# A DLRM tower on one core: half-height diagonals, lookups from the bytes of the tables, ids spread early, gathers without pauses

## The chip, the cores and the metric

The kernel runs on one core of a Trainium2 chip. The metric is the time of one execution on the device in microseconds (us). The kernel before takes 266.44 us, the median of three runs from 266.31 to 266.97. One more execution was profiled; it took 265.84 us, and its span from the first to the last instruction is 264.1 us. All rows shown are of that one.

## What is computed

512 samples have 39 categorical fields each. Each field's id picks a row of 32 floats from its own table. Each pair of fields goes through a 32 x 32 matrix of its own and gives one number; the 741 numbers and 16 dense inputs go through three layers.

```python
e = jnp.stack([tbl_f[ids[:, f]] for f in range(39)], axis=1)      # 512 x 39 x 32, float32
p, q = e[:, ROW, :], e[:, COL, :]                                  # the 741 pairs i < j
z = jnp.einsum('bpc,apc,bpa->bp', p, w, q)
h = jnp.concatenate([z, dense_ctx], axis=1)                        # 757
h = jnp.maximum(h @ W_top1 + b_top1, 0.0)                          # 512
h = jnp.maximum(h @ W_top2 + b_top2, 0.0)                          # 256
y = h @ W_top3
```

## The kernel before

**Blocks.** Four fields make a block of 128 rows (4 x 32 features) by 512 samples. There are ten blocks J = 0 to 9, the last with three fields. They stand transposed in `eT[:, J, :]`. Blocks 3 and 5 to 9 are *gathered*; blocks 0, 1, 2 and 4 are *looked up*.

**Gathered blocks.** GpSimd (POOL) issues one indirect DMA per field and 128 samples (L368), 92 in all, and after nearly each a memset of a scrap tile, `pause` (L375), for which the next gather waits. TensorE (PE) transposes a block in four products (L528) into PSUM bank `side_ps`, and ScalarE (ACT) copies it to `eT` (L415).

**Looked-up blocks** (h = 0 to 3). Their 16 fields have tables of 1000 or 1250 rows, which lie in SBUF as 125 partitions times 8 or 10 slices (`NSLICE`). A product of one-hot vectors with a slice picks the row.
- *ids*: PE spreads the ids of four fields over 125 partitions (L503, four products into the banks 0 to 3 of `t_ps`), and ACT copies them as 16-bit floats, `ids_half[h]` (L398).
- *split* and *rest*: the float32 table is written as a sum of three bf16 parts. ACT makes a part (L405, *split*), and `table_rest` (L302) subtracts it from the table and later makes the third. VectorE (DVE) does that for h = 0 to 2, POOL for h = 3.
- *look*: per slice DVE compares the ids with the slice's row numbers (L461, `hot`, four buffers), and PE makes three parts x four fields = 12 products (L517), all into one bank.
- *keep*: ACT copies the bank to `eT` (L412).

**Quads.** A quad is a pair of blocks (J, I), I <= J. For I < J there are four tiles, one for each field r of block J: a product of 32 rows of `w_sb` with 32 rows of `eT[:, J]` gives 128 x 512 (L551). The four use four row groups of the array. For I = J, the diagonal, six pairs are left. They stand in two tiles of 128 rows (`DIAGONAL`), one product each. DVE multiplies two tiles at a time with `eT[:, I]` (L476): 100 multiplications. `t_ps` has room for three such pairs of tiles, `prod` for six. *sums*: PE adds the 32 features of each pair with the selector `sel` (L564), four tiles in four column groups, into `z_ps`; 32 tiles fill it, and ACT copies it to `z_sb` (L418). There are 55 quads and 190 tiles. Rows of `z_sb` that no pair takes get the 16 dense inputs by DMA, two at a time (`DENSE_ROWS`).

**Layers.** As soon as z blocks are there, *early* products of the first layer go to `side_ps` (L575); ACT keeps them (L427, L432), POOL adds them (L384). At the end: four products for the last z block (L583), four additions (L484), four ReLUs (L435), eight products of the second layer (L589, output by output), two ReLUs (L438), and two products for y (L594).

**Order.** `plan()` writes one list of steps, and each engine walks through it and does its own part, in order. The first 32 steps are written by hand: the three first lookups one after another, with quads 0 and 1 in between. In the loop over q a quad is followed by the sums of the quad two before, and one batch of two slices of lookup 3 goes behind each of the quads 4 to 8. SyncE (SP) issues all other loads at the start: ids, tables 0 to 2, weights of J = 0 to 2, table 3, the other weights, and the matrices of the layers.

```python
def w_tile(q, i):
    J, I, _ = QUADS[q]
    return W_BASE[J] + I + (i if I == J else 0)
```

## Time and profile before

| | |
|---|---|
| median of three runs | 266.44 us |
| profiled execution | 265.84 us |
| its span | 264.1 us |
| PE, weight loads, DVE, ACT, POOL busy | 213.4, 63.4, 152.5, 39.4, 140.0 us |
| mean granted TensorE clock | 0.922 |
| moved by DMA | 10.34 MB, nearly all before 30 us |

### The profile page before, as it was taken

How to read it: one execution, taken by the hardware profiler on the slowest of the kernel's cores; microseconds unless marked ns; L12 is line 12 of the kernel's file. 1: busy time of each engine (PE TensorE's matmuls, PEld its weight loads, DVE VectorE, ACT ScalarE, POOL GpSimd, SP SyncE). 2: the span in 40 equal slices, each digit the busy share in tenths (PEclk: the TensorE clock that was granted, in tenths of full speed). 3: DMA queues.
4: the chain of work that ended last, by engine and by line, in shares of the span. 5: the costliest groups of instructions: out<-in, count | busy, mean ns of one | idle time of the engine just before them, and what ended most of it. 6: DMA issues, size and time to landing. Idle time of an engine off the chain costs nothing.

```text
span 264.1 us, 3189 instructions
## 1 busy us (share of the span) xinstructions
PE 213.4 (81%) x1276; PEld 63.4 (24%) x1276; DVE 152.5 (58%) x146; ACT 39.4 (15%) x51; POOL 140.0 (53%) x199
## 2 busy tenths in 40 slices
PE   2097855796658699669968759999999899989896
PEld 1032211322112223122212122333232233222241
DVE  2628876565653578356643370589797655645330
ACT  4433840010000001000000101110000101000141
POOL 8889459988888888888888810000001012311100
PEclk9999999799965799956998865999999999999999
DMA  6999300000000000000000000000000000000000
GB/s 168 287 374 400 114 0 14 7 12 10 11 12 12 12 10 17 10 12 10 12 17 10 12 5 0 2 1 0 2 1 1 0 2 0 0 0 1 2 0 0
DMA packets 6681, 10.34 MB, mean 39 GB/s; under 512 B 1973, under 2 KB 4341, under 8 KB 6666
## 3 DMA queue, kind: packets, MB, share of 16 engines
q1 hardware_dynamic: 3722, 8.62, 10.0%
q0 software_dynamic: 2944, 1.51, 3.6%
q8 instruction: 10, 0.16, 0.3%
q14 instruction: 5, 0.04, 0.0%
HBM read 10.12 MB, written 0.00 MB: 38 GB/s over the span
## 4 chain that ended last, share of the span: by engine, by line
PE 71%; DVE 13%; issue 11%; ACT 2%; another core or an unknown queue 1%; POOL 1%; DVEq 0%; POOLq 0%
PE t_ps L551 30%; PE z_ps L564 18%; PE side_ps L575 8%; DVE hot L461 6%; DVE prod L476 5%; PE side_ps L517 4%; PE t_ps L589 3%; PE z_ps L517 2%; PE t_ps L517 2%; PE side_ps L528 2%; PE t_ps L583 1%; DVE tabs L302 1%; DVE part L302 1%; PE t_ps L503 1%
## 5 line engine op out<-in xcount | busy, mean ns | idle before, releaser
L476 DVE TENSOR_TENSOR prod<-t_ps,eT 128x1024 f32<-128x1024 f32 (+1 forms) x100 | 112.6, 1167 | 84.6 <-PE t_ps L551 60.1
L368 POOL DMA_INDIRECT gathered<-tbl,ids_sb x92 | 93.8, 1019 | 15.7 <-issue 15.2
L551 PE MATMUL t_ps<-eT,w_sb 32*128 32x512 f32 (+1 forms) x380 | 89.8, 685 | 12.7 <-issue 9.4
L564 PE MATMUL z_ps<-prod,sel 128*32 128x512 f32 x380 | 54.4, 631 | 1.2 <-DVE prod L476 1.2
L384 POOL TENSOR_TENSOR tabs<-tabs 128x512 f32<-128x512 f32 x8 | 10.1, 1268 | 84.8 <-ACT tabs L432 84.8
L551 PEld LDWEIGHTS t_ps<-eT,w_sb 32*128 32x128 f32 (+1 forms) x380 | 28.0, 197 | 71.7 <-issue 55.7
L461 DVE TENSOR_SCALAR hot<-ids_half,row_of 125x2048 bf16<-125x2048 f16 x34 | 29.4, 914 | 0.3 <-PE t_ps L517 0.3
L375 POOL MEMSET pause<- 128x256 f32 x86 | 29.1, 339 | 0.1
L575 PE MATMUL side_ps<-z_sb,w_sb 128*128 128x512 f32 x40 | 22.9, 691 | 1.4 <-ACT eT L415 1.4
L517 PE MATMUL t_ps<-hot,part 125*32 125x512 bf16 x192 | 14.6, 447 | 9.8 <-DVE part L302 7.0
L517 PE MATMUL side_ps<-hot,part 125*32 125x512 bf16 x120 | 10.1, 472 | 10.9 <-DVE hot L461 8.5
L564 PEld LDWEIGHTS z_ps<-prod,sel 128*32 128x32 f32 x380 | 8.2, 110 | 38.8 <-issue 25.4
L517 PE MATMUL z_ps<-hot,part 125*32 125x512 bf16 x96 | 7.3, 461 | 7.8 <-DVE hot L461 7.6
L415 ACT ACTIVATE eT<-side_ps 128x512 f32<-128x512 f32 (+1 forms) x6 | 3.6, 596 | 48.5 <-PE side_ps L528 48.5
L575 PEld LDWEIGHTS side_ps<-z_sb,w_sb 128*128 128x128 f32 x40 | 7.5, 206 | 13.3 <-issue 11.2
L432 ACT ACTIVATE tabs<-side_ps 128x512 f32<-128x512 f32 x8 | 4.8, 597 | 37.8 <-PE side_ps L575 37.8
L302 DVE TENSOR_TENSOR tabs<-tabs,part 125x1024 f32<-125x1024 f32 x3 | 3.7, 1225 | 10.9 <-issue 6.0
L405 ACT ACTIVATE part<-tabs 125x1024 bf16<-125x1024 f32 (+1 forms) x8 | 8.9, 1107 | 6.6 <-POOL tabs L302 2.7
L503 PE MATMUL t_ps<-ids,spread 16*125 16x512 f16 x16 | 6.0, 513 | 4.0 <-DVE spread L447 4.0
L517 PEld LDWEIGHTS t_ps<-hot,part 125*32 125x32 bf16 x192 | 4.5, 107 | 19.9 <-DVE part L302 7.8
L398 ACT ACTIVATE ids_half<-t_ps 125x2048 f16<-125x2048 f32 x4 | 7.5, 1872 | 11.8 <-issue 6.5
L418 ACT ACTIVATE z_sb<-z_ps 128x512 f32<-128x512 f32 x6 | 3.6, 597 | 32.0 <-PE z_ps L564 17.1
(37 smaller groups left out, 59.7 us busy)
## 6 DMA issues: line engine op xcount, KB each, us to landing
w_sb<-w SPq DMA_DIRECT2D x1, 1536.0 KB
gathered<-tbl,ids_sb POOLq DMA_INDIRECT x92
tabs<-hot SPq DMA_DIRECT2D x3, 448.0 KB
w_sb<-wst SPq DMA_DIRECT2D x2, 640.0 KB, 13.0
w_sb<-wst SPq DMA_DIRECT2D x1, 576.0 KB
tabs<-hot SPq DMA_DIRECT2D x1, 560.0 KB
w_sb<-wst SPq DMA_DIRECT2D x1, 512.0 KB
w_sb<-w SPq DMA_DIRECT2D x1, 512.0 KB
```

The costliest lines, as they stand in the source:

```text
L302: engine.tensor_tensor(parts[2][h][0:HP, :, :] if i else tab[h][0:HP, :, :], tab[h][0:HP, :, :], parts[i][h][0:HP, :, :], ALU.subtract).th ...
L368: pool.indirect_dma_start(gathered[J][:, b, K * r:K * r + K], None, tables[f], bass.IndirectOffsetOnAxis(ap=ids_sb[:, F * b + f:F * b + f ...
L375: pool.memset(pause[:, :], 0.0).then_inc(paused, 1)
L384: pool.tensor_tensor(h_early[0][:, m, :], h_early[0][:, m, :], h_early[1][:, m, :], ALU.add).then_inc(early_added, 1)
L405: act.activation(parts[i][h][0:HP, :, :], tab[h][0:HP, :, :], ACT.Copy).then_inc(part_made, 1)
L461: dve.tensor_scalar(hot[n % HOT_BUFS][0:HP, :, :], ids_half[h][0:HP, :, :], row_of[NSLICE[h]][0:HP, c:c + 1], None, ALU.is_equal).then_inc ...
L476: dve.tensor_tensor(prod[:, p % XSLOTS, 0:n, :], t_ps[:, s:s + n, :], eT[:, I:I + 1, :].broadcast_to([P, n, B]), ALU.mult).then_inc(multip ...
L503: mm = pe.matmul(t_ps[0:HP, r, :], spread[:, G * h + r, :], ids16[:, :], start=True, stop=True)
L517: mm = pe.matmul(look_ps[h][K * r:K * r + K, :], parts[i][h][0:HP, r, K * c:K * c + K], hot[n % HOT_BUFS][0:HP, r, :], start=(c == 0 and i ...
L551: mm = pe.matmul(t_ps[:, 2 * (p % TSLOTS) + i - first, :], w_sb[rows, w_tile(q, i), :], eT[rows, J, :], start=True, stop=True)
L564: mm = pe.matmul(z_ps[K * (u % G):K * (u % G) + K, :], sel[:, u // G, :], prod[:, p % XSLOTS, t - FIRST_TILE[p], :], start=(u < G), stop=( ...
L575: mm = pe.matmul(side_ps[:, :], w1_sb[:, zb, P * m:P * m + P], z_sb[:, zb, :], start=(zb == ROUNDS[n][0]), stop=(zb == ROUNDS[n][-1]))
```

## The change

1. **Diagonals.** The six pairs of a diagonal are put so that tile 0 needs only the fields 0 and 1 of block J as a source and tile 1 the fields 2 and 3. Each tile is then a product of 64 rows (`source_rows`), the first in rows 0 to 63 of the array, the second in 64 to 127, and both share one 128 x 128 weight tile. `WTILES` falls by one per block. The free rows of z move, and with them the dense inputs.
2. **Lookups by bytes.** A float32 word is its upper half, read in place as a bf16 number, and a lower half of two bytes. The upper half needs no part of its own: the product reads the table at a stride of two. ACT makes the two lower parts by reading single bytes at a stride of four (*lower*, one scaled by 256), as two passes a table. PE gathers the upper half in one bank and both lower bytes in another. The keep is two ACT copies, one writes the upper halves of the words of `eT`, one the lower halves as 16-bit integers. All *split* and *rest* steps are gone, on DVE and on POOL.
3. **Ids.** PSUM is one tensor of eight banks. The ids of h = 0 go to banks 0 to 3, those of h = 1 to 3 to banks 4 to 7; the lookups take banks 0 and 1, 2 and 3, 0 and 1, 6 and 7. The spreads of h = 0 and 1 stand back to back at the start. `hot` has six buffers.
4. **Gathers** stand back to back: no `pause`.
5. **Plan.** The three first lookups stand without a quad in between; lookup 3 stands in four batches between the quads 0 to 3.
6. **Second layer** input by input: for each of four inputs, both outputs.

```diff
-HOT_BUFS = 4
+HOT_BUFS = 6
-DIAGONAL = [[(2, 0), (0, 1), (1, 2), (1, 3)], [(3, 0), (3, 2)]]
+DIAGONAL = [[(0, 1), (0, 2), (1, 3)], [(2, 1), (3, 0), (3, 2)]]
+LAST_DIAGONAL = [(2, 0), (0, 1), (1, 2)]
-PAUSE = 256
-POOL_RESTS = {3: (3, 0), 4: (3, 1)}
...
+def source_rows(q, i):
+
+    J, I, n = QUADS[q]
+    if I < J:
+        return slice(K * i, K * i + K)
+    return slice(P // n * i, P // n * i + P // n)
...
-        parts = [[sb(f"part{i}_{h}", [P, G, NSLICE[h] * K], BF16) for h in range(NHOT)] for i in range(3)]
+        upper = [tab[h].bitcast(BF16) for h in range(NHOT)]
+        bytes_of = [tab[h].bitcast(U8) for h in range(NHOT)]
+        lower = [[sb(f"lower{i}_{h}", [P, G, NSLICE[h] * K], BF16) for h in range(NHOT)] for i in range(2)]
...
+        look_ps = [[ps[:, bank, :] for bank in banks] for banks in [(0, 1), (2, 3), (0, 1), (6, 7)]]
+        ids_ps = [ps[0:HP, bank:bank + G, :] for bank in (0, 4, 4, 4)]
...
-            for n, (J, r) in enumerate(fields):
+            for J, r in fields:
...
-                    if n < len(fields) - 1 and not (n in POOL_RESTS and b == NCHUNK - 1):
-                        if pauses:
-                            pool.wait_ge(paused, pauses)
-                        pool.memset(pause[:, :], 0.0).then_inc(paused, 1)
-                        pauses += 1
-                if n in POOL_RESTS:
-                    table_rest(pool, *POOL_RESTS[n])
...
+                elif step[0] == "lower":
+                    h = step[1]
+                    act.wait_ge(tab_in[h], 16 * len(tab_pieces))
+                    for i in range(2):
+                        act.activation(lower[i][h][0:HP, :, :], bytes_of[h][0:HP, :, 1 - i::4], ACT.Copy,
+                                       scale=256.0 if i == 0 else 1.0).then_inc(lower_made, 1)
...
-                        act.activation(eT[:, J, :], look_ps[h], ACT.Copy).then_inc(eT_made, 1)
+                        words = eT[:, J, :]
+                        act.activation(words.bitcast(BF16)[:, 1::2], look_ps[h][0], ACT.Copy)
+                        act.activation(words.bitcast(U16)[:, 0::2], look_ps[h][1], ACT.Copy).then_inc(eT_made, 1)
...
+                        for r in range(G):
+                            pe.matmul(look_ps[h][0][K * r:K * r + K, :],
+                                      upper[h][0:HP, r, 2 * K * c + 1:2 * K * c + 2 * K:2],
+                                      hot[n % HOT_BUFS][0:HP, r, :], start=first, stop=last)
...
-                            rows = slice(K * i, K * i + K) if I < J else slice(0, P)
+                            rows = source_rows(q, i)
...
-            for m in range(M2):
-                for k in range(M1):
-                    if m == 0:
-                        pe.wait_ge(h1_kept, k + 1)
+            for k in range(M1):
+                pe.wait_ge(h1_kept, k + 1)
+                for m in range(M2):
```

How the order moves. First VectorE at the start, from its first work on a table; `hot` is a compare, `tabs` and `part` are the rests. Before:

```order
L302 TENSOR_TENSOR tabs<-tabs,part_0 125x1024
L461 TENSOR_SCALAR hot<-ids_half,row_of 125x2048 x2
L302 TENSOR_TENSOR part_0<-tabs,part_0 125x1024
L461 TENSOR_SCALAR hot<-ids_half,row_of 125x2048 x3
L302 TENSOR_TENSOR tabs<-tabs,part_1 125x1024
L461 TENSOR_SCALAR hot<-ids_half,row_of 125x2048 x3
L302 TENSOR_TENSOR part_1<-tabs,part_1 125x1024
L461 TENSOR_SCALAR hot<-ids_half,row_of 125x2048 x4
L302 TENSOR_TENSOR tabs<-tabs,part_2 125x1024
L461 TENSOR_SCALAR hot<-ids_half,row_of 125x2048 x4
L302 TENSOR_TENSOR part_2<-tabs,part_2 125x1024
```

and with the change:

```order
L451 TENSOR_SCALAR hot<-ids_half,row_of 125x2048 x24
L466 TENSOR_TENSOR prod<-ps,eT 128x1024
L451 TENSOR_SCALAR hot<-ids_half,row_of 125x2048 x2
L466 TENSOR_TENSOR prod<-ps,eT 128x1024 x2
L451 TENSOR_SCALAR hot<-ids_half,row_of 125x2048 x3
L466 TENSOR_TENSOR prod<-ps,eT 128x1024
L451 TENSOR_SCALAR hot<-ids_half,row_of 125x2048 x3
L466 TENSOR_TENSOR prod<-ps,eT 128x1024 x2
L451 TENSOR_SCALAR hot<-ids_half,row_of 125x2048 x2
```

The six rests of DVE are gone, all 24 compares of the first three lookups stand in one row, and the ten of the fourth between the first six multiplications, not behind the eighth to the fifteenth.

TensorE from the end of lookup 1 (`part_1`) on; L551 are quads, L564 sums. Before:

```order
L517 MATMUL t_ps<-hot,part_1 32x512 x48
L551 MATMUL t_ps<-eT,w_sb 128x512 x2
L517 MATMUL z_ps<-hot,part_2 32x512 x48
L551 MATMUL t_ps<-eT,w_sb 128x512 x4
L517 MATMUL z_ps<-hot,part_2 32x512 x48
L551 MATMUL t_ps<-eT,w_sb 128x512 x2
L564 MATMUL z_ps<-prod,sel 32x512 x2
L551 MATMUL t_ps<-eT,w_sb 128x512 x4
L528 MATMUL side_ps<-ident,gathered 128x128 x4
L564 MATMUL z_ps<-prod,sel 32x512 x2
L551 MATMUL t_ps<-eT,w_sb 128x512 x4
L564 MATMUL z_ps<-prod,sel 32x512 x4
```

and with the change, from the last slice of lookup 2 on (L507 the upper half, L512 the lower parts, L545 quads):

```order
L507 MATMUL ps<-hot,tabs 32x512 x4
L512 MATMUL ps<-hot,lower_2 32x512 x8
L545 MATMUL ps<-eT,w_sb 128x512 x2
L507 MATMUL ps<-hot,tabs 32x512 x4
L512 MATMUL ps<-hot,lower_3 32x512 x8
L507 MATMUL ps<-hot,tabs 32x512 x4
L512 MATMUL ps<-hot,lower_3 32x512 x8
L545 MATMUL ps<-eT,w_sb 128x512 x4
L507 MATMUL ps<-hot,tabs 32x512 x4
L512 MATMUL ps<-hot,lower_3 32x512 x8
```

Quad 0 stood ahead of lookup 2 and quad 1 within it; both now stand behind it, and the batches of lookup 3 start between them.

GpSimd around the first rest, in the middle of its gathers. Before:

```order
L375 MEMSET pause 128x256
L368 DMA gathered<-tbl,ids_sb 128x32
L302 TENSOR_TENSOR tabs<-tabs,part_3 125x1280
L368 DMA gathered<-tbl,ids_sb 128x32
L375 MEMSET pause 128x256
```

and with the change, from the row numbers of the slices on:

```order
L352 IOTA row_int 128x8
L352 IOTA row_int 128x10
L354 AFFINE_SELECT ident<-ident 128x128
L356 AFFINE_SELECT sel<-sel 128x256
L359 AFFINE_SELECT sel<-sel 128x256
L366 DMA gathered<-tbl,ids_sb 128x32 x92
L375 TENSOR_TENSOR tabs<-tabs 128x512 x8
```

The pauses and both rests are gone from the row of gathers; the additions of the first layer follow as before.

## Rows read from the trace of the kernel before

**Rows 1.** The page: busy time by engine, and the granted TensorE clock in 40 slices.
```profile
PE 213.4 (81%) x1276; PEld 63.4 (24%) x1276; DVE 152.5 (58%) x146; ACT 39.4 (15%) x51; POOL 140.0 (53%) x199
...
PEclk9999999799965799956998865999999999999999
```

**Rows 2.** Busy time by stretch: engines (x count), granted clock, DMA share, GB/s.
```profile
0.00:35.70 35.70, 21.89 (x212) 7.53 (x212) 20.97 (x24) 17.51 (x17) 25.90 (x42) 1.00 0.77 248
35.70:54.20 18.50, 10.74 (x111) 3.75 (x112) 12.11 (x12) 2.10 (x3) 16.70 (x18) 0.91 0.05 8
54.20:93.40 39.20, 28.31 (x216) 7.77 (x217) 21.88 (x22) 1.19 (x2) 35.03 (x52) 0.83 0.07 12
93.40:164.90 71.50, 57.98 (x281) 15.61 (x284) 36.97 (x32) 4.36 (x7) 52.27 (x80) 0.83 0.07 11
164.90:247.70 82.80, 81.02 (x437) 23.97 (x431) 57.75 (x54) 9.13 (x15) 9.96 (x8) 1.00 0.00 1
247.70:264.10 16.40, 13.50 (x36) 4.79 (x30) 2.80 (x5) 5.08 (x8) 0.19 (x1) 1.00 0.01 1
```

**Rows 3.** Timeline, first lookups: start us, us, engine, what; xcount; idle before.
```profile
6.01 1.88 ACT L398 ACTIVATE ids_half<-t_ps 125x2048 f16<-125x2048 f32 x1 [2.14 <-PE t_ps L503]
7.79 1.05 ACT L405 ACTIVATE part<-tabs 125x1024 bf16<-125x1024 f32 x1
...
52.87 0.60 ACT L412 ACTIVATE eT<-z_ps 128x512 f32<-128x512 f32 x1 [12.93 <-PE z_ps L517]
...
12.98 2.75 PE L517 MATMUL t_ps<-hot,part 125*32 125x512 bf16 x24 [7.00 <-DVE part L302]
15.66 1.96 PE L503 MATMUL t_ps<-ids,spread 16*125 16x512 f16 x4
...
31.31 2.82 PE L517 MATMUL t_ps<-hot,part 125*32 125x512 bf16 x48 [0.80 <-DVE hot L461]
...
30.51 2.74 DVE L461 TENSOR_SCALAR hot<-ids_half,row_of 125x2048 bf16<-125x2048 f16 x4
...
3.03 1.84 POOL L368 DMA_INDIRECT gathered<-tbl,ids_sb  x1 [0.36 <-DMA ids_sb<-ids]
```

**Rows 4.** Timeline of PE between the fourth lookup's batches.
```profile
83.16 2.09 PE L551 MATMUL t_ps<-eT,w_sb 32*128 32x512 f32 x8
```

**Rows 5.** Timeline of DVE beside gathers, near 95 us and near 140 us.
```profile
95.51 6.88 DVE L476 TENSOR_TENSOR prod<-t_ps,eT 128x1024 f32<-128x1024 f32 x6 [0.84 <-PE t_ps L551]
...
137.22 1.22 DVE L476 TENSOR_TENSOR prod<-t_ps,eT 128x1024 f32<-128x1024 f32 x1 [0.19 <-remote]
140.12 1.22 DVE L476 TENSOR_TENSOR prod<-t_ps,eT 128x1024 f32<-128x1024 f32 x1 [1.68 <-remote]
141.55 1.23 DVE L476 TENSOR_TENSOR prod<-t_ps,eT 128x1024 f32<-128x1024 f32 x1 [0.21 <-PE t_ps L551]
...
152.97 1.23 DVE L476 TENSOR_TENSOR prod<-t_ps,eT 128x1024 f32<-128x1024 f32 x1 [4.49 <-remote]
```

**Rows 6.** Timeline of POOL: one gather beside a compare, and the last gathers.
```profile
60.90 1.31 POOL L368 DMA_INDIRECT gathered<-tbl,ids_sb  x1 [0.17 <-issue]
...
146.86 0.95 POOL L368 DMA_INDIRECT gathered<-tbl,ids_sb  x1 [0.17 <-issue]
...
148.30 0.95 POOL L368 DMA_INDIRECT gathered<-tbl,ids_sb  x1 [0.17 <-issue]
...
152.05 0.94 POOL L368 DMA_INDIRECT gathered<-tbl,ids_sb  x1 [0.30 <-issue]
```

**Rows 7.** Timeline, late quads: PE's diagonal and four-row-group products, DVE's multiplications.
```profile
187.63 1.99 PE L551 MATMUL t_ps<-eT,w_sb 128*128 128x512 f32 x4
...
190.54 1.14 PE L551 MATMUL t_ps<-eT,w_sb 32*128 32x512 f32 x8
...
191.72 10.27 DVE L476 TENSOR_TENSOR prod<-t_ps,eT 128x1024 f32<-128x1024 f32 x9 [0.84 <-PE t_ps L551]
```

**Rows 8.** Timeline of PE, second layer.
```profile
253.05 7.03 PE L589 MATMUL t_ps<-prod,w_sb 128*128 128x512 f32 x16
```

More of the change, by code:

```diff
@@ L66 @@
 LAST_QUAD = [max(q for q in range(NQUAD) if QUADS[q][0] == J) for J in range(NBLK)]
-W_BASE = [sum(J + 2 for J in range(_J)) for _J in range(NBLK + 1)]
+W_BASE = [sum(J + 1 for J in range(_J)) for _J in range(NBLK + 1)]
 WTILES = W_BASE[NBLK]
@@ L115 @@
 _taken = {(TILE_BASE[q] + i, c) for q in range(NQUAD) for i, tile in enumerate(sources(q)) for _, c in tile}
[L116 to L118 removed]
+_free = [z_row(t, c) for t in range(NTILE) for c in range(G) if (t, c) not in _taken]
+DENSE_ROWS = []
+while len(DENSE_ROWS) < NDENSE // 2:
+    _a, _b = _free[:2]
+    if _a // P == _b // P:
+        DENSE_ROWS.append((min(_a, _b), abs(_a - _b)))
+    _free = _free[2 if _a // P == _b // P else 1:]
 DENSE_BLOCKS = sorted({first // P for first, _ in DENSE_ROWS})
@@ L140, in there @@
         return ("z", zb) in names and sum(s[0] == "quad" for s in names[names.index(("z", zb)):]) > Z_LAG
-    steps += [("ids", 0), ("split", 0, 0), ("rest", 0, 0), ("look", 0, 0, 2), ("split", 0, 1), ("rest", 0, 1),
-              ("ids", 1), ("split", 1, 0), ("look", 0, 2, 5), ("rest", 1, 0), ("split", 1, 1), ("look", 0, 5, 8),
-              ("ids", 2), ("keep", 0), ("rest", 1, 1), ("split", 2, 0), ("look", 1, 0, 4), ("rest", 2, 0),
-              ("split", 2, 1), ("ids", 3), ("look", 1, 4, 8), ("keep", 1), ("rest", 2, 1), ("split", 3, 0),
-              ("quad", 0), ("look", 2, 0, 4), ("quad", 1), ("look", 2, 4, 8), ("split", 3, 1), ("keep", 2), ("quad", 2)]
-    sums(0, True)
-    look = [("look", 3, c, c + 2) for c in range(0, NSLICE[3], 2)]
-    for q in range(3, NQUAD):
+    steps += [("ids", 0), ("lower", 0), ("ids", 1), ("look", 0, 0, 3), ("lower", 1), ("ids", 2), ("look", 0, 3, 8),
+              ("keep", 0), ("lower", 2), ("ids", 3), ("look", 1, 0, 8), ("lower", 3), ("keep", 1), ("look", 2, 0, 8),
+              ("keep", 2), ("quad", 0), ("look", 3, 0, 2), ("quad", 1), ("look", 3, 2, 5), ("quad", 2),
+              ("look", 3, 5, 8), ("quad", 3), ("look", 3, 8, 10), ("keep", 4), ("keep", 3)]
+    sums(1, True)
+    for q in range(4, NQUAD):
         J = QUADS[q][0]
@@ L161, in plan @@
         sums(q - SEL_LAG - 1, True)
-        if look and q >= FIRST_QUAD[2] + 1:
-            steps.append(look.pop(0))
-            if not look:
-                steps.append(("keep", 4))
     sums(NQUAD - 2, True)
@@ L168, in plan @@
     sums(NQUAD - 1, True)
-    pool = [("rest", *s) for s in POOL_RESTS.values()]
-    return [s for s in steps if s not in pool]
+    return steps
 PLAN = plan()
-SPLITS = [s[1:] for s in PLAN if s[0] == "split"]
 TURNS = [s[1] for s in PLAN if s[0] == "keep"]
@@ L180 @@
 assert sorted(TURNS) == list(range(NBLK))
-assert [T for T in TURNS if T in LOOKED] == LOOKED
+assert [T for T in TURNS if T in LOOKED] == LOOKED and [T for T in TURNS if T in GATHERED] == GATHERED
 def turns(J):
```

99 lines of the change are left out of this document (39 added, 60 removed).

## The prediction

> **What bounds the kernel now.** I read the page's busy shares and its clock line first [rows 1]. TensorE (PE) is busy 81% of the span, VectorE (DVE) 58%, and the granted clock has several dips. An 81% average says little, so next come the busy times by stretch [rows 2]. I set the cuts at the multiplications L476, the one chain that runs through the kernel: there are 100, numbered 0 to 99. Number 0 starts near 35.7 us, 3 near 54.2, 15 near 93.4, 46 near 164.9, and 99 ends near 247.7. The four stages between them have different limits.
> - To 54.2 us three lookup blocks are built. PE is busy 32.6 of 54.2 us, DVE 33.1. Neither is full. They wait for each other, because each compare needs its ids and each product needs the three parts of its table, which ACT and DVE make in turn.
> - From 54.2 to 93.4 the fourth lookup is slipped between quads. PE is idle 10.9 us, at a mean clock of 0.83.
> - From 93.4 to 164.9 only quads and the first early products run, yet 31 multiplications take 71.5 us: 2.31 us each. (The row counts 32, as number 46 starts just ahead of the cut.)
> - From 164.9 to 247.7 the same kind of work runs at 54 in 82.8 us: 1.53 each. Here PE is busy 81.0 of 82.8 us. This is the kernel at its limit.
> - The tail is 16.4 us.
>
> So the kernel has a PE limit for a third of its span, and two thirds in which it waits. The third stage needs a word. VectorE starts at 137.22, 140.12 and 141.55 us [rows 5]: steps of 2.90 and 1.43 us, where the products it waits for had been issued long before. GpSimd's gather and pause repeat every 1.44 us (146.86 to 148.30) [rows 6]. TensorE's results reach VectorE on the beat of the gathers. Such steps fill this stage until a last wait of 4.49 us before 152.97 [rows 5], and the last gather is issued at 152.05 [rows 6]. I can't say what ties the two together; the trace shows only that they go together and end together. Where PE then idles, its clock falls: 0.83 over the stage [rows 2].
>
> **The change, part by part.** The sum is made in the profiled execution: span 264.1 us, 265.84 with what lies around it, 0.6 below the median of 266.44.
>
> *First three lookups.* The first ids_half ends at 7.89 us (6.01 + 1.88 [rows 3]); nothing ahead of that changes. The two lower parts are two ACT passes of the same element count as the old split, 1.05 each [rows 3]. A read of single bytes at a stride is not in the trace. I take 1.05, by the same number of elements; the bounds are 0.6 (the 512-element keep) and twice 1.05. Block 0 can start at 7.89 + 2.10 = 10.0, against 12.98. A slice costs PE 2.75 / 2 = 1.375 at the low clock level and 2.82 / 4 = 0.705 at the high one [rows 3]. With eight slow slices and one spread of ids at 1.93 to 1.96 (as the ones at 4.04 and 15.66 took; four products of 0.49) it ends at 10.0 + 11.0 + 1.9 = 22.9; as the level rises before its end, 22.2. Blocks 1 and 2 are 16 slices. DVE makes a compare in 2.74 / 4 = 0.685, PE needs 0.705, so PE sets it: 11.3 and 1.1 for the last ids, to 34.6. The keep is now two ACT passes of 0.60: 35.8 against 52.87 + 0.60 = 53.5 before [rows 3]. What is gone from the chain is six rests on DVE, two on POOL, and the late spreading of the ids. **Gain: 17.7 us.**
>
> *Fourth lookup and the first quads.* Ten slices now stand in four batches between quads 0 to 3, that is six multiplications. DVE and PE take turns, so I add nearly all: 10 x 0.685 + 10 x 0.705 + 4 quads of 1.07 + 6 x 1.18 = 25.3, less some 3 for compares that run beside products: 22.3, to 58.1. Then two keeps (1.2), the transpose and keep of block 3 (1.2), and nine multiplications at 1.18: number 15 starts at **71.1**, against 93.4. The 1.18 is the run of nine in 10.27 us, 1.13 apart [rows 7], with 0.05 for the hand-over. The bound above: if PE falls to the low level in this stage, as it did around 83 us (a pair of quad products took 2.09, not 1.14 [rows 4, 7]), it costs 10 x 0.67 + 4 x 0.95 = 10.5 us more. I take 0 for the sum and keep 10.5 for the range.
>
> *Gathers back to back.* With the pause a step is 1.44 us, without it 1.25: the last four have none, and stand from 148.30 to 152.05 [rows 6]. 92 steps of 1.25 from 3.03, where the first starts as before [rows 3], end at 118; beside compares a gather took 1.31, not 0.95 [rows 6], and some 15 to 20 will, which adds 5: **123 us** against 154. No block is needed earlier than it comes: block 5 (gather 32) is there by 48 us, and its transpose stands behind multiplication 21, past 80 us. The price of the added density is in the next step.
>
> *Quads beside gathers.* From 71.1 to 123 us, 52 us, the quads again run beside gathers. Before, one took 2.31. If releases come once per gather step, they come at 1.25 / 1.44 of that, 2.01; and three of the 31 were diagonals, of which below, 0.08. I take 1.92 per multiplication: 27 of them, so number 42 starts at 123. The lower bound is 1.18 (VectorE alone), the upper one 2.31.
>
> *The rest.* 58 remain, at 1.53: 88.7 us. A diagonal was two products of 128 rows one behind the other, 1.91 us on PE [rows 7] (187.63 to 189.54), and becomes two of 64 rows in different rows of the array. Products in four row groups overlap: four in 1.07 [rows 7] (190.54 to 191.61). Two by two is not in the trace; I take 1.07, with 1.91 (no overlap) as the other bound. Three diagonals stand behind number 42: 2.5 us. In this stretch PE is full, so they count. 123 + 88.7 - 2.5 = 209.2. The six others stand earlier, where PE waits, and I count only the 0.08 above.
>
> *Second layer input by input.* Its eight products took 7.03 us with no gap between them, and the last ReLU follows them [rows 8]. Their number and the last one's end stay. The first ReLU moves later but hides behind the last product as before; if it did not, it would cost one ReLU, under 1 us. I take 0. Tail: 16.4.
>
> *Six compare buffers, dense rows, smaller weight loads.* All weights had landed before they were used; nothing here is on the path.
>
> Sum: 209.2 + 16.4 = 225.6 us of span, and 1.7 around it: **227 us**, 39 us (15%) less.
>
> **Two rules against it.** In the trace a gather beside a compare takes 0.36 longer, and the compare is no slower [rows 6]. The Trainium skill (SBUF — State Buffer, Who interferes with whom) states more: VectorE in a 2-port mode and GpSimd exclude each other for the whole instruction, "Whoever issues first gets the shared pair". If all 34 compares, now close together, shut the gathers out for their whole 0.685, the gathers end 23 us late and not 5, at 141 us: 18 us more at 1.92 in place of 1.53, or 3.7 us, and a time of 231. By that rule; the trace shows partial delay only.
>
> The clock went down in the stages where PE waited and stayed at 1.00 where it was full [rows 2]. The Trainium skill (TensorE: Matmul & The Clock Gate, What's actually happening) says that the low level is the default and activity lifts it. The trace agrees, with 0.83 against 1.00. It would make the alternating fourth lookup slow: the 10.5 us above. Number 15 then starts at 81.6, 21 or 22 follow beside gathers and not 27, and 5.4 x 1.53 = 8.3 us are lost at the end: 235.
>
> **Rivals.**
> 1. *No beat.* The delay of stage three doesn't come back, as quads near 95 us ran beside gathers with six multiplications in 6.88 us [rows 5]. Then the 52 us hold 34 multiplications at 1.53 and not 27: 10.7 less, **216**; at VectorE's own 1.18 they would hold 44, and it would be 201. For it: gathers ran all the time since 3 us, and the beat came only after that. Against it: it ended with the gathers.
> 2. *More of both.* The fourth lookup at the low clock level, so that number 15 starts at 81.6, and quads at 2.31 up to 123 us: 18 of them and not 27, which leaves 9 x 1.53 = 13.8 for the end: **241**. With gathers that end late as well it comes to 247.
> 3. *Slower.* The pause is what lets PE's releases through. Without it, none passes until the gathers end at 123 us. If that holds from number 0 on, the kernel stands still from 35.8 to 123 us. Then follow the 35.3 us that lead to number 15, 85 at 1.53 less six diagonals (125), and 16.4 + 1.7: **301**. It is slower than before from (266.4 - 227) / 1.53 = 26 multiplications held back, so when fewer than 16 of the 42 are done at 123. Against it: the last four gathers have no pause, and VectorE still started at 152.97 [rows 5].
> 4. *The byte parts don't come at the price of floats.* At 2.1 each, four passes on the path until block 1 add 4.2: 231.
>
> **How the numbers follow.** Forecast with the small additions of the two rules and rival 4 (220 to 236): 0.55. Rival 1 (206 to 219): 0.26. Rival 2 (237 to 250): 0.14. Rival 3: 0.05, of which I give 0.01 to no change. A measurement of this kernel tells 0.3% from nothing. The range 207 to 243 leaves out the low end of rival 1, the high end of rival 2, and rival 3. Faster 0.95, same 0.01, slower 0.04.
>
> **What would show it.** The keep of block 2 ends near 36 us, multiplication 15 starts near 71, the last gather is issued near 122, and behind it quads run at 1.5 us per multiplication with PE full. Between 71 and 123, VectorE's starts should stand on a beat of 1.25 or its multiples. A diagonal takes 1.07. Steps of 1.43 in spite of a gather step of 1.25 would make my link to the gathers wrong. A first keep late by over 3 us would put the fault in the byte parts or the clock; number 15 after 80, in the fourth lookup.

## The result, and the profile after

The changed kernel takes 331.32 us (median of 10 runs, 326.81 to 335.55). The kernel before takes 266.1 us beside it (median of 10 runs, 263.6 to 269.7). The ratio is 1.241, with a 95% interval of 1.234 to 1.248: slower by 24%, where I forecast 227 us and gave slower a chance of 0.04. The profiled execution is one of the slower ones of this kernel, 334.33 us with a span of 332.6, where the fast ones end at 331.5; its steps and stretches recur in e13.

The page of the changed kernel, with its busy times and its 40 slices, answers to [rows 1]:

```profile
PE 225.2 (68%) x1276; PEld 66.7 (20%) x1276; DVE 139.5 (42%) x140; ACT 42.0 (13%) x55; POOL 101.1 (30%) x111
...
PE   4875322222222223956768999999999999999997
...
POOL 7777777777777730000000000000000011131200
PEclk9985555555555555695778999999999999999999
```

One slice is 8.3 us. PE's digits are 2 from the sixth slice to the fifteenth. POOL's are 7 up to the fourteenth, and PE comes back about two slices behind POOL's end. The busy times by stretch answer to [rows 2] (stretch, its length, then PE, weight loads, DVE, ACT and POOL with counts; granted clock; DMA share; GB/s):

```profile
20.00:40.00 20.00, 9.55 (x24) 1.88 (x24) 1.53 (x2) 1.25 (x1) 15.12 (x17) 0.57 0.41 133
40.00:120.00 80.00, 16.97 (x29) 3.26 (x29) 1.69 (x2) 0.00 (x0) 60.56 (x64) 0.50 0.09 13
120.00:133.00 13.00, 4.21 (x11) 0.73 (x14) 0.75 (x1) 3.24 (x5) 0.00 (x0) 0.50 0.01 1
...
235.50:315.50 80.00, 78.22 (x432) 22.52 (x436) 56.84 (x53) 9.13 (x15) 9.26 (x8) 1.00 0.00 1
```

In 80 us from 40 to 120 TensorE ran 29 products, VectorE two compares, and GpSimd 64 gathers. The DMA share of 0.09 says that transfers aren't the limit. The timeline of 3 of these 80 us shows how they pass:

```profile
95.02 0.94 POOL L366 DMA_INDIRECT gathered<-tbl,ids_sb  x1 [0.30 <-issue]
95.07 0.59 PE L507 MATMUL ps<-hot,tabs 125*32 125x512 bf16 x1 [2.21 <-issue]
96.27 0.95 POOL L366 DMA_INDIRECT gathered<-tbl,ids_sb  x1 [0.30 <-issue]
96.47 0.10 PEld L507 LDWEIGHTS ps<-hot,tabs 125*32 125x32 bf16 x1 [2.70 <-issue]
97.52 0.94 POOL L366 DMA_INDIRECT gathered<-tbl,ids_sb  x1 [0.30 <-issue]
97.87 0.59 PE L507 MATMUL ps<-hot,tabs 125*32 125x512 bf16 x1 [2.21 <-issue]
```

A product is 0.59 us long here, at the lower clock; the products at that clock right behind this stretch are about as long. But products stand 2.80 us apart (95.07, 97.87), with a weight load half-way (96.47): **one instruction of TensorE per 1.40 us**. The releaser is "issue", so no semaphore is waited for; these products belong to one group of four, with no wait written between them. The gathers go on at 1.25 us and are not held up.

The products are only half of it. What is later still is the news of them: the semaphore increment by which a product tells other engines that it has ended, its *report* for short. ACT's keep of block 0 and VectorE's compare number 13 (counted from 0; there are six buffers) both wait for the eighth slice of block 0, and for nothing of TensorE's behind it:

```profile
45.37 0.59 PE L512 MATMUL ps<-hot,lower 125*32 125x512 bf16 x1 [2.21 <-issue]
129.38 0.75 ACT L403 ACTIVATE eT<-ps 128x512 bf16<-128x512 f32 x1 [108.14 <-remote]
129.39 0.75 DVE L451 TENSOR_SCALAR hot<-ids_half,row_of 125x2048 bf16<-125x2048 f16 x1 [29.16 <-remote]
```

The last product of that slice is the one at 45.37 us. It ended at 45.96, and both engines, long idle, started 83.4 us later. VectorE's compares before this one start at 23.66, 35.59, 65.69 and 99.29 us, and the products that they wait for had ended at 17.2, 18.5, 21.2 and 27.1. At each of the five moments TensorE has started exactly 31 products more than have been reported. My reading is that the reports pass slowly and in order while gathers are issued, and that TensorE is held back once 31 products are unreported, which is why it still ran freely until about 18 us. The late starts are measured; what carries the reports is not seen.

The end of it, on PE:

```profile
127.28 0.59 PE L507 MATMUL ps<-hot,tabs 125*32 125x512 bf16 x1 [1.52 <-issue]
128.67 1.31 PE L507 MATMUL ps<-hot,tabs 125*32 125x512 bf16 x2 [0.80 <-issue]
131.47 0.59 PE L512 MATMUL ps<-hot,lower 125*32 125x512 bf16 x1 [1.49 <-issue]
132.89 1.06 PE L512 MATMUL ps<-hot,lower 125*32 125x512 bf16 x7 [0.83 <-issue]
133.34 1.03 PE L507 MATMUL ps<-hot,tabs 125*32 125x512 bf16 x4
```

The last gather is issued at 118.81 us, but TensorE stays slow until 132.9. The gathers run from 3.0 us; (132.9 - 3.0) / 92 = 1.41 us for each. It reads as if something is owed 1.41 us per gather, is handed a gather every 1.25 us, and works off the rest after the last one. Multiplication 0 starts at 147.5 us, number 15 at 192.0, number 99 ends at 316.2, and 16.4 us of tail follow: 332.6 us of span.

The rows that answer to [rows 3] and [rows 7], ACT's and PE's:

```profile
7.79 1.99 ACT L394 ACTIVATE lower<-tabs 125x1024 bf16<-125x1024 uint8 x2
...
144.85 0.74 ACT L403 ACTIVATE eT<-ps 128x512 bf16<-128x512 f32 x1 [3.81 <-PE ps L512]
145.45 0.72 ACT L404 ACTIVATE eT<-ps 128x512 uint16<-128x512 f32 x1
...
190.61 1.13 PE L545 MATMUL ps<-eT,w_sb 64*128 64x512 f32 x4
```

The two byte passes take 1.99 us together, where the sum had 2.10, and a diagonal on two 64-row products takes 1.13 us in place of 1.99. The parts cost what they should. What failed is what stands between them.

### The profile page after: what moved, and what is told of

It reads as the page before. It is cut to its first block, busy times and chain, and to the rows that moved or that the text cites. A ratio compares the mean times of both kernels' runs of the same rounds, so it can differ in the third digit from the quotient of the medians.

```text
span 332.6 us, 3094 instructions
## 1 busy us (share of the span) xinstructions
PE 225.2 (68%) x1276; PEld 66.7 (20%) x1276; DVE 139.5 (42%) x140; ACT 42.0 (13%) x55; POOL 101.1 (30%) x111
## 3 DMA queue, kind: packets, MB, share of 16 engines
q0 software_dynamic: 2944, 1.51, 2.8%
## 4 chain that ended last, share of the span: by engine, by line
PE 66%; issue 27%; DVE 4%; ACT 2%; POOL 1%; DVEq 0%; POOLq 0%
PE ps L545 21%; PE ps L558 15%; PE ps L512 12%; PE ps L507 6%; PE ps L569 6%; PE ps L582 2%; DVE prod L466 2%; PE ps L493 2%; DVE hot L451 1%; PE ps L577 1%; PE ps L523 1%; ACT ids_half L389 1%; PE ps L588 1%; ACT eT L403 0%; ACT eT L407 0%
## 5 line engine op out<-in xcount | busy, mean ns | idle before, releaser
L466 DVE TENSOR_TENSOR prod<-ps,eT 128x1024 f32<-128x1024 f32 (+1 forms) x100 | 110.9, 1165 | 57.0 <-PE ps L545 47.1
L512 PE MATMUL ps<-hot,lower 125*32 125x512 bf16 x272 | 47.5, 544 | 49.8 <-issue 49.4
L545 PE MATMUL ps<-eT,w_sb 32*128 32x512 f32 (+2 forms) x380 | 75.9, 661 | 2.6 <-ACT eT L404 1.5
L507 PE MATMUL ps<-hot,tabs 125*32 125x512 bf16 x136 | 29.5, 536 | 37.0 <-issue 24.2
L558 PE MATMUL ps<-prod,sel 128*32 128x512 f32 x380 | 51.8, 604 | 0.0
L545 PEld LDWEIGHTS ps<-eT,w_sb 32*128 32x128 f32 (+2 forms) x380 | 23.9, 189 | 53.1 <-issue 33.5
L512 PEld LDWEIGHTS ps<-hot,lower 125*32 125x32 bf16 x272 | 13.8, 122 | 74.1 <-issue 72.4
L569 PE MATMUL ps<-z_sb,w_sb 128*128 128x512 f32 x40 | 20.3, 621 | 1.4 <-ACT eT L407 1.4
L403 ACT ACTIVATE eT<-ps 128x512 bf16<-128x512 f32 x4 | 3.0, 746 | 144.2 <-remote 108.1
L507 PEld LDWEIGHTS ps<-hot,tabs 125*32 125x32 bf16 x136 | 7.5, 117 | 57.2 <-issue 42.8
L558 PEld LDWEIGHTS ps<-prod,sel 128*32 128x32 f32 x380 | 8.1, 108 | 34.4 <-issue 19.9
L394 ACT ACTIVATE lower<-tabs 125x1024 bf16<-125x1024 uint8 (+1 forms) x8 | 8.4, 1105 | 0.0
```

What stands on the lines that cost most here:

```text
L466: dve.tensor_tensor(prod[:, p % XSLOTS, 0:n, :], ps[:, s:s + n, :], eT[:, I:I + 1, :].broadcast_to([P, n, B]), ALU.mult).then_inc(multipli ...
L507: pe.matmul(look_ps[h][0][K * r:K * r + K, :], upper[h][0:HP, r, 2 * K * c + 1:2 * K * c + 2 * K:2], hot[n % HOT_BUFS][0:HP, r, :], start= ...
L512: mm = pe.matmul(look_ps[h][1][K * r:K * r + K, :], lower[i][h][0:HP, r, K * c:K * c + K], hot[n % HOT_BUFS][0:HP, r, :], start=(first and ...
L545: mm = pe.matmul(ps[:, 2 * (p % TSLOTS) + i - first, :], w_sb[rows, w_tile(q), :], eT[rows, J, :], start=True, stop=True)
L558: mm = pe.matmul(z_ps[K * (u % G):K * (u % G) + K, :], sel[:, u // G, :], prod[:, p % XSLOTS, t - FIRST_TILE[p], :], start=(u < G), stop=( ...
L569: mm = pe.matmul(side_ps, w1_sb[:, zb, P * m:P * m + P], z_sb[:, zb, :], start=(zb == ROUNDS[n][0]), stop=(zb == ROUNDS[n][-1]))
```

## The experiments

Theory A says that gathers take a share of something that TensorE's instructions need, 1.41 us each. It was written with the issue of the instructions in mind; the rows above say that their reports need it too. All kernels of one group ran on one chip, beside runs of the kernel before (its medians there: 269.36 for e1 to e4, 271.55 for e5 to e8, 275.93 for e9 to e12, and 265.17 for e13), so ratios are compared across groups. The edit that puts a pause of `PAUSE` columns back is this one in e1, e3, e6 and e9 to e12; e5 changes its condition, and e7 its length:

```
+                    if n < len(fields) * NCHUNK - 1:
+                        if pauses:
+                            pool.wait_ge(paused, pauses)
+                        pool.memset(pause[:, :], 0.0).then_inc(paused, 1)
+                        pauses += 1
```

**e1: the changed kernel with the old pause (256 columns).**

> The changed kernel with the pause of the kernel before put back between all gathers (256 columns, a step of about 1.44 us). Theory A, gathers at a step of 1.25 us crowd TensorE's instructions out of something they share, and a gather takes about 1.41 us of it: the stretch of one TensorE product per 2.8 us is gone, first multiplication before 40 us, span 215 to 240 us. Rival B, the slow stretch comes from the byte lookups (weights read at a stride of two in place, byte reads on ScalarE): still one product per 2.8 us, 320 us or more.

Measured: 252.69 us (250.18 to 253.75), ratio 0.938 (0.930 to 0.945). The pause alone is worth 79 us, and with it the change gains 6%. The stretch of one product per 2.8 us is gone and multiplication 0 starts at 32.8 us, as theory A had it, but its range of 215 to 240 us is missed: the slow quads of the kernel before are still there. Multiplications 15 to 46 take 75.5 us. The rows show late reports, and not late products:

```profile
82.48 1.14 PE L555 MATMUL ps<-eT,w_sb 32*128 32x512 f32 x8
87.10 1.23 DVE L476 TENSOR_TENSOR prod<-ps,eT 128x1024 f32<-128x1024 f32 x1 [3.59 <-PE ps L555]
88.50 1.23 DVE L476 TENSOR_TENSOR prod<-ps,eT 128x1024 f32<-128x1024 f32 x1 [0.17 <-remote]
```

The products of multiplication 22 had ended at 83.6 us, and VectorE was idle from 83.5; it started at 87.10. Summed over multiplications 15 to 45, the time that VectorE sat idle with its own product already done is 29.8 us here and 26.1 us in the kernel before. It is 0.8 us in e3.

**e2: the kernel before without its pauses.**

```
-                    if n < len(fields) - 1 and not (n in POOL_RESTS and b == NCHUNK - 1):
+                    if False:
```

> The kernel before with its pauses taken out and nothing else. Theory A: TensorE is held at one product per 2 to 3 us from about 20 us until some time behind the last gather, total 300 to 345 us. Rival B: no such stretch, gathers end near 125 us, total 240 to 266 us.

Measured: 331.38 us in one run. The old kernel has neither byte lookups nor the new diagonals nor the new banks, and it is slow in the same way: 62 us more than with its pauses. So the loss is that of one part of the change, the gathers without pauses. That the two times are equal is chance. Here GpSimd issues no gather from 24 to 47 us, because of the first rest of table 3, and most of the first three lookups gets through. The other 76 gathers start at 46.9 us. TensorE is slow until 152.9, and the last late start of VectorE is at 155.97; 46.9 + 76 x 1.41 gives 154. For a part of that time TensorE isn't slow, it has nothing to do:

```profile
69.34 1.11 PE L528 MATMUL side_ps<-ident,gathered 128*128 128x128 f32 x4
77.84 1.93 PE L564 MATMUL z_ps<-prod,sel 128*32 128x512 f32 x8
90.64 0.60 ACT L415 ACTIVATE eT<-side_ps 128x512 f32<-128x512 f32 x1 [25.32 <-remote]
125.57 2.75 PE L517 MATMUL side_ps<-hot,part 125*32 125x512 bf16 x24 [45.80 <-DVE hot L461]
```

The transpose of block 3 ended at 70.45 us and ACT, idle, kept it at 90.64. From 79.8 to 125.6 TensorE waits for compares of VectorE. VectorE stands before the multiplications 6 and 7, whose products had ended at 73.0 and 77.9 us, and starts them at 112.34 and 123.54.

**e3: the changed kernel with a pause of 512 columns.**

> The changed kernel with a pause of 512 columns (a step of about 1.7 us, gathers end near 160 us). Theory A: the shared place has time to spare, so VectorE's starts stand on no beat at all, and it is the fastest so far: 205 to 225 us, 5 to 15 us under the one with 256. Rival B: 320 us or more. Rival C, any gather beside a product costs the product time whatever the step: same as with 256 or slower, as the gathers last longer.

Measured: 223.56 us (223.01 to 224.72), ratio 0.828 (0.821 to 0.834). That is in the range, but 29 us under e1 and not 5 to 15. Three busy rows and the clock:

```profile
51.00:72.00 21.00, 14.22 (x96) 4.21 (x96) 8.71 (x9) 1.92 (x3) 19.02 (x25) 0.67 0.06 10
72.00:126.00 54.00, 53.30 (x338) 15.17 (x340) 45.59 (x41) 4.36 (x7) 48.70 (x66) 1.00 0.06 11
126.00:206.00 80.00, 78.22 (x432) 22.46 (x428) 56.82 (x54) 9.13 (x15) 41.89 (x52) 1.00 0.03 6
```

Beside gathers, from 72 to 126 us, PE is now busy 53.3 of 54 us at a clock of 1.00. A gather costs TensorE nothing as long as the next one comes 1.655 us later. The rival that any gather costs products has fallen.

**e4: only the 16 gathers of block 3, without pauses.** Plain loads of other data, left out below, take the place of the other 76.

```
-            fields = [(J, r) for J in GATHERED for r in range(FIELDS_IN[J])]
+            fields = [(J, r) for J in GATHERED[:1] for r in range(FIELDS_IN[J])]
```

> The changed kernel with only the 16 gathers of block 3; blocks 5 to 9 are filled by one plain load each with other data, so 76 gathers are left out. Theory A: no slow stretch, 203 to 215 us, which is what the other five parts of the change give without gathers. Rival B: 300 us or more.

Measured: 229.94 us in one run. The slow stretch is there, but short:

```profile
20.08 1.33 PE L515 MATMUL ps<-hot,lower 125*32 125x512 bf16 x4 [0.30 <-issue]
22.22 0.59 PE L515 MATMUL ps<-hot,lower 125*32 125x512 bf16 x1 [0.80 <-issue]
...
25.76 1.35 PE L515 MATMUL ps<-hot,lower 125*32 125x512 bf16 x6 [1.49 <-issue]
26.90 1.48 PE L515 MATMUL ps<-hot,lower 125*32 125x512 bf16 x8
```

It ends by 26.5 us; 3.0 + 16 x 1.41 gives 25.6. From number 15 to number 99 this kernel and e3 both take 123.6 us, start to start. The length of the stretch goes with the number of gathers. The forecast of theory A, no slow stretch and 203 to 215 us, is missed by 15 us: number 0 starts at 45.1 us against 35.6 in e3, with the stretch of these 16 back-to-back gathers before it, and the fourth lookup takes 42.4 us more to number 15.

**e5: a long pause behind every fourth gather only.** Four gathers then take 6.57 us (99.03 to 105.60 in its trace), as with 512 columns behind each.

```
+                    if n % NCHUNK == NCHUNK - 1 and n < len(fields) * NCHUNK - 1:
```

> The changed kernel with a pause only behind every fourth gather, as long (1920 columns) as makes four gathers take what they took with 512 columns behind each, 6.6 us. Theory A1 (what counts is the mean rate: a gather leaves some 1.41 us of work that TensorE's instructions queue behind, and a backlog of 3 x 0.16 us is soon worked off): 224 to 230 us. Rival D (what counts is the distance from each gather to the next: three of four follow without a pause, as in the changed kernel): multiplications at the changed kernel's pace for three quarters of the gathers, 280 to 320 us.

Measured: 232.57 us (230.94 to 236.7), ratio 0.856 (0.847 to 0.864). Its POOL:

```profile
101.53 0.94 POOL L370 DMA_INDIRECT gathered<-tbl,ids_sb  x1 [0.30 <-issue]
102.78 0.94 POOL L370 DMA_INDIRECT gathered<-tbl,ids_sb  x1 [0.30 <-issue]
103.72 1.72 POOL L377 MEMSET pause<- 128x1920 f32 x1
105.60 0.95 POOL L370 DMA_INDIRECT gathered<-tbl,ids_sb  x1 [0.17 <-issue]
```

The time is near the forecast of theory A and far from that of the distance between two gathers (280 us and more), but 2.6 us over its upper end. The mean rate decides; bursts cost something on top, of which number 15 shows 4.1 us (86.5 against 82.4 in e3) and number 46 shows 6.2.

**e6, e9 and e7: where the limit lies, and whether more pause is better.**

> The changed kernel with 384 columns of pause behind every gather: a step of about 1.55 us. Theory A1 (1.41 us of each step is taken, 0.14 us is left to TensorE's instructions, against 0.03 at 256 columns and 0.25 at 512): between 224 and 252 us, nearer to 224, since a step of 1.55 us clears what has piled up; say 228. Rival E (a limit that lies between 1.55 and 1.655 us): as with 256 columns, 245 to 253 us.

> The changed kernel with 320 columns of pause: a step of about 1.50 us. Theory A1 (a gather takes 1.41 us of what TensorE's instructions need; 0.09 us of each step is left, where 256 columns leave 0.03 and 384 leave 0.14): between 253 and 223 us, with some beat in the quads, say 230. If it is 223 to 225, the limit is passed between 1.44 and 1.50 us; if it is over 240, it lies above 1.50.

> The changed kernel with 768 columns of pause (a step of about 1.87 us) behind the first 48 gathers and 512 behind the rest. Theory A1 with a cost left at 1.655 us: the fourth lookup (34 to 72 us, at the lower clock with 512 columns) gets shorter and the time falls under 223, to 212 to 220 us. Rival F (with 512 columns nothing is left of the gathers' cost, the fourth lookup is slow by its own waits between TensorE and VectorE): 223 us, or more by what a later block 6 makes the quads wait.

Measured: e6 223.44 us (222.58 to 224.31), ratio 0.822 (0.815 to 0.829); e9 236.14 us (233.14 to 239.26) in the third group, whose runs scattered more, so that no ratio is given for it; e7 233.22 us (233.13 to 233.32), ratio 0.858 (0.852 to 0.864). Steps are those near 100 us, where no compare is beside them:

| pause, columns | gather step, us | median, us | multiplications 15 to 46, us |
|---|---|---|---|
| 0 (the change) | 1.25 | 331.32 | 43.6, behind all gathers |
| 256 (e1) | 1.44 | 252.69 | 75.5 |
| 320 (e9) | 1.50 | 236.14 | 53.9 |
| 384 (e6) | 1.55 | 223.44 | 43.9 |
| 512 (e3) | 1.655 | 223.56 | 43.6 |

The slowing ends between 1.50 and 1.55 us. That is some 0.1 us above 1.41, which I take for TensorE's own share; the runs don't show it apart. The values of e1 and e9 in the last column are what a rate just over the limit costs. VectorE's idle time behind finished products goes with them: 29.8 us in e1, 8.7 in e9, 1.1 in e6, 0.8 in e3. e6 is 0.6 us under its range and nearer to 224 than to the 228 that I had said. In e7 nothing was gained in the fourth lookup (number 6 starts at 73.9 us, in e3 at 71.3), and block 6 came late: number 42 to 46 took 12.5 us against 7.8. With 512 columns the gathers' cost is gone, as the rival had it, and a still wider pause only delays the last blocks.

**e8: the kernel before with 512 columns.**

```
-PAUSE = 256
+PAUSE = 512
```

> The kernel before with 512 columns of pause instead of 256. Theory A1: the slow stretch before 154 us goes; with multiplication no. 15 at about 90 us and 84 more at 1.53 us plus the tail of 17 us it ends at 235 to 243 us, so that of the 43 us between 266.4 and 223.6 us some 26 come from the pause alone and 17 from the other parts of the change. Rival G (in the kernel before the gathers bind by their own end): the last block lands later, at 165 to 170 us, and the time stays at 262 to 270 us.

Measured: 243.64 us (241.98 to 245.57), ratio 0.894 (0.886 to 0.903). One number makes the old kernel 28 us faster; the time is 0.6 us above the upper end of what I expected. Multiplications 15 to 46 take 45.4 us where they took 71.4, and 25.2 of these 26.0 us are VectorE's idle time behind finished products, which falls from 26.1 us to 0.9. It also gives the worth of the other parts of the change, pause against pause: 243.64 - 223.56 = 20.1 us, where I had 17. By the traces, number 15 starts at 99.15 against 82.36 (16.8 us), from there to the end of number 99 it takes 128.3 against 124.2 (4.1), and the tail 16.4 in both.

**e10: compares ahead.** With 384 columns the fourth lookup (33 to 70 us) is the last weak stage: PE is busy 13.77 of 21 us from 49 to 70, at a clock of 0.67. Beside the pause, the change is in VectorE's order alone:

```
+DVE_PLAN = list(PLAN)
+for _i in range(1, len(PLAN)):
+    if PLAN[_i][:2] == ("look", 3) and PLAN[_i - 1][0] == "quad":
+        DVE_PLAN[_i - 1], DVE_PLAN[_i] = DVE_PLAN[_i], DVE_PLAN[_i - 1]
```

> 384 columns of pause, and on VectorE the compares of each batch of the fourth lookup one quad earlier, ahead of the multiplications of that quad (TensorE's order as it is). Theory H (in 33 to 70 us TensorE and VectorE wait for each other in turn: compares of a batch queue behind multiplications that wait for TensorE's quad, and TensorE's batch waits for the compares, so that the clock falls too): TensorE has some 24 us of work there at the lower clock out of 37 us; the stretch shrinks by 8 to 15 us and the time is 209 to 216 us. Rival (the lower clock sets it, whatever the order): 221 to 224 us.

Measured: 215.9 us (215.76 to 217.17): **the fastest version**. The ratio is 0.788 (0.776 to 0.799), but the kernel before scattered in this group (271.92 to 278.2), so it is no verdict. The firm comparison is with e12 of the same group, which is e6 but for the second layer: 221.92 to 227.0 us. First the row of e6, then two of e10:

```profile
49.00:70.00 21.00, 13.77 (x96) 4.04 (x96) 8.41 (x9) 1.92 (x3) 18.85 (x27) 0.67 0.09 11
```

```profile
33.00:61.00 28.00, 25.19 (x232) 7.38 (x228) 23.57 (x24) 1.93 (x3) 25.19 (x35) 1.00 0.08 11
61.00:116.00 55.00, 46.80 (x268) 13.01 (x260) 35.80 (x31) 4.36 (x7) 49.05 (x72) 0.88 0.08 12
```

Number 15 starts at 60.8 us against 80.7, so 19.9 us are won, more than the 8 to 15 expected, part of it by the clock, which stays at 1.00. But only 7.4 reach the end. The gathers are now late instead:

```profile
108.87 1.12 PE L537 MATMUL ps<-ident,gathered 128*128 128x128 f32 x4 [5.19 <-DMA gathered<-tbl,ids_sb]
```

Number 46 starts at 117.2 against 124.6. The next bound is the rate of the gathers, which e9 forbids to raise much.

**e11 and e12: the diagonals and the second layer, each as before.**

```
-    return slice(P // n * i, P // n * i + P // n)
+    return slice(0, P)
```

> 384 columns of pause, and the diagonals as in the kernel before (two 128-row products into each, with weights of their own). If the two 64-row products run at once as the rows say (1.13 us for a diagonal's four products instead of 1.99), seven diagonals behind the fourth lookup cost 6 to 7 us more where TensorE sets the pace and less where VectorE does: 226 to 230 us. If nothing comes of them: 223.4 us.

> 384 columns of pause, and the second layer output by output, as before. I put the part of the change at nothing: 223.4 us within a microsecond. Rival (the second output's first products start early and shorten the tail): 1 to 2 us more than 223.4.

Measured: e11 225.89 us (225.32 to 228.75), ratio 0.821 (0.805 to 0.838); e12 224.41 us (221.92 to 227.0). A diagonal is two products, in four records, and not the four products of that expectation. Against e6 the medians say 2.5 us for the diagonals, and the ratios say nothing, as the kernel before scattered in that group. The traces are clearer: from the start of number 15 to the end of number 99 it takes 128.7 us in e11 and 124.6 in e6, 4.1 more. Behind number 46, where three diagonals are left and PE is full, it is 2.6 of them. I had expected 6 to 7 in all; the four earlier diagonals partly hide. For the second layer no effect can be seen: e12 is 1.0 us above e6, within its own scatter of 5 us.

**e13: gathers of 64 rows.** Still 92 gathers without pauses; plain loads of other data, left out below, fill partitions 64 to 127.

```
-                        gathered[J][:, b, K * r:K * r + K], None, tables[f],
-                        bass.IndirectOffsetOnAxis(ap=ids_sb[:, F * b + f:F * b + f + 1], axis=0),
+                        gathered[J][0:HALF, b, K * r:K * r + K], None, tables[f],
+                        bass.IndirectOffsetOnAxis(ap=ids_sb[0:HALF, F * b + f:F * b + f + 1], axis=0),
```

> The changed kernel without pauses, every gather fetching 64 rows instead of 128 (92 gathers as before; partitions 64 to 127 of the gathered tiles are filled once by plain loads of other data, so the embeddings of half of the batch are not the right ones). Theory J (the price goes by rows or descriptors: 1.41 us for 128 rows is 0.70 for 64): nothing piles up, and TensorE runs at its own pace from the start, 205 to 225 us. Rival K (the price is that of one gather instruction, 1.41 us whatever it fetches): the slow stretch up to about 133 us stays and the time is 320 to 335 us. If POOL's step shrinks as well, the stretch lasts 92 times the price whatever the step, and its end tells the price.

Measured: 332.5 us in one run. Half the rows, and nothing is gained:

```profile
96.44 0.90 POOL L371 DMA_INDIRECT gathered<-tbl,ids_sb  x1 [0.30 <-issue]
96.66 0.58 PE L498 MATMUL ps<-ids,spread 16*125 16x512 f16 x1 [2.22 <-issue]
97.65 0.91 POOL L371 DMA_INDIRECT gathered<-tbl,ids_sb  x1 [0.30 <-issue]
98.06 0.10 PEld L512 LDWEIGHTS ps<-hot,tabs 125*32 125x32 bf16 x1 [2.61 <-issue]
...
133.07 1.06 PE L517 MATMUL ps<-hot,lower 125*32 125x512 bf16 x8
```

GpSimd's step is 1.20 us here, a little under 1.25, TensorE's is 1.40 as before (96.66, 98.06), and the stretch ends at 133 us as before, though the last gather is issued at 116.1. The reports are late as before too: five compares start 8.0 to 79.2 us behind the products that they wait for, and each time TensorE is again 31 products ahead (in e4 it is so for two compares). The price of 1.41 us is that of one gather instruction, the same for 64 and 128 rows and for steps of 1.20 and 1.25 us.

## Why the prediction was wrong

**First three lookups: the sum held.** Keep of block 2 was to end at 35.8 us. In the changed kernel it can't be seen, as the slow stretch begins at 20 us; in e3 it ends at 33.55 + 0.73 = 34.3. The byte passes cost 1.00 each, the two-pass keep 1.32 instead of 1.2.

**Fourth lookup: the upper bound came true, in part by luck.** I took number 15 at 71.1 us, and kept 10.5 us for the low clock, which gives 81.6. With a pause that is wide enough it starts at 80.7 (e6) and 82.4 (e3), with clocks of 0.57 to 0.67 up to number 6. The rule of the Trainium skill on the clock (TensorE: Matmul & The Clock Gate, What's actually happening), which I had weighed as a small addition, was the better reading here: the stage idles, and it runs at the low level. e10 shows the reverse: PE busy 90%, clock 1.00. But the clock is not all of it. From number 0 to number 15 it is 47.6 us in e6 and 41.6 in e1, where the clock was 0.79 and 0.88, against 35.3 in the sum. By that comparison about half of the 12 us is the clock, an estimate. The rest I put down to the order of VectorE's work, with which e10 takes 27.8 us.

**Gathers back to back: right on the rate, on everything else wrong.** The last gather is issued at 118.8 us, close to the 118 of undisturbed steps, since only 13 of the 34 compares ran beside them. In e6 and e3, with all compares there, they end 6.1 and 7.5 us later than their steps (3.1 + 91 x 1.55 = 144.2 against 150.3; 153.7 against 161.2). That is near my 5, and far from the 23 that full exclusion by the shared port would give. What I said beside it, that the compare is no slower, is wrong, and [rows 6] don't show it. The compares of the kernel before and of the changed one:

```profile
L461 DVE TENSOR_SCALAR hot<-ids_half,row_of 125x2048 bf16<-125x2048 f16 x34 | 29.4, 914 | 0.3 <-PE t_ps L517 0.3
L451 DVE TENSOR_SCALAR hot<-ids_half,row_of 125x2048 bf16<-125x2048 f16 x34 | 24.5, 761 | 120.3 <-remote 110.3
```

The compare at 61.13 us, beside the gather of [rows 6], took 0.96 us; with nothing beside it one takes 0.75. On average it was 0.91 us before and 0.76 in the changed kernel, where 11 of the 13 beside gathers kept their 0.75. So it was mostly beside pauses and rests that compares got longer.

**The step that failed: "quads beside gathers", 1.92 us per multiplication.** Its premise was "if releases come once per gather step, they come at 1.25 / 1.44 of that". I had two equal numbers, 1.43 for the beat and 1.44 for the gather step, and read the beat as clocked by GpSimd's issue. The runs fit a server with a price of its own, 1.41 us per gather, that TensorE's reports must pass as well. With steps of 1.44 it keeps up by 0.03 us, and the reports get the crumbs: VectorE is late by 26.1 us over the stage. A shorter step does not make a faster beat; it takes away the crumbs. I took a limit for a rhythm, and so the sign of the effect was turned round: from 2.31 us per multiplication to a near standstill, not to 1.92. Between number 0 as forecast (35.8) and as it came (147.5) lie 112 us. Then 44.5 to number 15 at a low clock, where rival 3 had 35.3, and 124.2 to the end of 99.

**Rival 3 named it, and I dismissed it on a misread row.** "The pause is what lets PE's releases through" is what the runs show, releases being the reports of above. I held against it that the last four gathers of the kernel before have no pause and VectorE still started at 152.97. That row carries an idle time of 4.49 us [rows 5], from 148.5 to 152.97: just where the pauses end, at 148.3 [rows 6]. Four gathers at 1.25 add only 4 x 0.16 = 0.6 us of arrears, so no long standstill could be seen there; what could be seen spoke for the rival. Multiplication 42 started at 152.97 on products that had ended at 148.1. Its time, 301, lacked two things, and was below the measured one for them: the slow mode outlasts the last gather by 14 us, and it starts inside the lookups, at 20 us, so that all products of the first three are still to be done.

**The rest held.** From number 46 on a multiplication takes 1.51 us (80.0 / 53), diagonals included; the forecast is 1.53 less 2.5 us for three diagonals, 1.49. The three diagonals are worth 2.6, forecast 2.5; the tail is 16.4, forecast 16.4. That e3 lands at 223.6, near my 227, is partly luck: the fourth lookup is 11 us longer than in my sum, and the quads behind it 14 us shorter.

**What stays open.** What the 1.41 us are, what carries TensorE's reports, and what sets the limit of 31 products; no run varies it. Whether the recording of the instructions shares this way isn't tested either. Steps on PE are multiples of 0.70 us in the partial stretches, half of 1.41. The transfers are not it (DMA share 0.09, half the rows change nothing), nor GpSimd's busy time (in e3 it is busier than in the change, 156.1 us against 101.1). The Trainium skill (SBUF — State Buffer, Who interferes with whom) says that PE and ACT never wait on anyone for the on-chip memory. These rows name no wait for memory, only "issue" and reports that come late, so they do not contradict the port rule; but whoever reads it as leave to issue gathers freely beside TensorE is wrong by 65 us here.

## What to carry to other kernels

If GpSimd issues many indirect gathers beside TensorE's work, look at their distance: here steps of 1.50 us and less cost time, 1.55 us did not, and a memset of 384 columns behind each gather turned 331 us into 223. Look for it where an idle engine starts long after the product that it waits for has ended, not only at TensorE. When a beat in one engine equals a period of another, vary the period before you reckon with it: it may be a capacity that is just met, and then a faster producer makes the consumer slower. And an idle time that is longest exactly where a condition changes is a measurement of that condition; read it before citing the row behind it.
